# The ternary level of the final weights: three fused VectorE instructions or five GpSimd instructions

## What was changed

Three VectorE instructions go. GpSimd makes the same sum in five instructions, each waiting for the one before: mask, comparison in place, difference, multiplication by the level, sum with the variation. They are issued behind the inverse deviation of block 2. GpSimd's wait ahead of the gather into slot 4 is now for the finished sum. VectorE's largest absolute value waits for that sum as well.

```diff
@@ GpSimd
+            def final_weights():
+                pool.wait_ge(s_wffn, 16)
+                pool.tensor_scalar(sign, ffn_nat, -W_THRESHOLD, None, ALU.is_lt).then_inc(s_sign, 1)
+                pool.wait_ge(s_sign, 1)
+                pool.tensor_scalar(ffn_nat, ffn_nat, W_THRESHOLD, None, ALU.is_gt).then_inc(s_sign, 1)
+                pool.wait_ge(s_sign, 2)
+                pool.tensor_tensor(ffn_nat, ffn_nat, sign, ALU.subtract).then_inc(s_sign, 1)
+                pool.wait_ge(s_sign, 3)
+                pool.tensor_scalar(ffn_nat, ffn_nat, W_LEVEL, None, ALU.mult).then_inc(s_sign, 1)
+                pool.wait_ge(s_sign, 4)
+                pool.wait_ge(s_wvar, 16)
+                pool.tensor_tensor(var_nat, ffn_nat, var_nat, ALU.add).then_inc(s_level, 1)
...
                 if i == 2:
-                    pool.wait_ge(s_sign, 2)
+                    pool.wait_ge(s_level, 1)
...
                 if has(i + 2):
                     inverse_std(i + 2)
+                if i == 0:
+                    final_weights()
@@ VectorE
             for r in range(PAIRS):
                 pair_kv_lo(0, r)
-            dve.wait_ge(s_wffn, 16)
-            dve.tensor_scalar(sign, ffn_nat, -W_THRESHOLD, None, ALU.is_lt).then_inc(s_sign, 1)
             clamp_z(1, 0)
...
             x_lo(2, E)
-            dve.wait_ge(s_sign, 1)
-            dve.scalar_tensor_tensor(sign, ffn_nat, W_THRESHOLD, sign, ALU.is_gt, ALU.subtract)\
-                .then_inc(s_sign, 1)
             odd_difference(2)
...
             reduce_angle(1)
-            dve.wait_ge(s_wvar, 16)
-            dve.wait_ge(s_sign, 2)
-            dve.scalar_tensor_tensor(var_nat, sign, W_LEVEL, var_nat, ALU.mult, ALU.add).then_inc(s_level, 1)
             dve.wait_ge(s_level, 1)
             largest(amax[:, FFN_W:FFN_W + 1], var_nat, s_amax[FFN_W])
             parts(1)
```

## What the kernel has to compute

```python
def reference(x, tok_weight, tok_extra, W_act, W_val, W_rec, weight, variation):
    h = tok_embedding(x, tok_weight, tok_extra)
    h = h + attn(layernorm(h), W_act, W_val, W_rec)     # two-tap products, cummax, complex scan, r ** 4
    x_q = where(ln > 0.33, 0.5, where(ln < -0.33, -0.5, 0))          # ln = layernorm(h)
    w_q = where(weight > 0.2, 0.6, where(weight < -0.2, -0.6, 0))    # 512 x 512
    return h + einsum('bsd,od->bso', x_q, w_q + variation)
```

## Where the time went without the edit

| | before |
|---|---|
| median of 3 runs | 823.08 us (820.14 to 823.22) |
| profiled execution | 824.29 us, span 822.5 us |
| TensorE busy | 786.3 us (96%) |
| VectorE busy | 709.2 us (86%) |
| ScalarE busy | 575.8 us (70%) |
| GpSimd busy | 146.8 us (18%) |
| chain that ended last | TensorE 87%, ScalarE 5%, VectorE 4%, DMA 2% |
| GpSimd's power of 128x4 (L279), 15 times | shortest 1.006, median 1.007, longest 1.947 us |

### Profiler output for the unedited kernel

The page is one execution under the profiler, slowest core; times in us unless marked ns, Lnnn a source line. Parts: engine busy times, 40 slices in busy tenths (PEclk is TensorE's granted clock), DMA queues, the critical chain, the costliest instruction groups (busy, mean ns, idle before and its releaser), DMA issues.

```text
span 822.5 us, 12339 instructions
## 1 busy us (share of the span) xinstructions
PE 786.3 (96%) x4746; PEld 465.3 (57%) x4746; DVE 709.2 (86%) x1145; ACT 575.8 (70%) x580; POOL 146.8 (18%) x114
## 2 busy tenths in 40 slices
PE   1797998999999999999999999999999999999998
PEld 0546474474746647475564747556474655747443
DVE  6699898989889898988888888888988888885897
ACT  4399877787687868586786767678586767856660
POOL 7304203003121212021030201203020020000001
PEclk9999899999999999999999999999999999999999
DMA  8926521419191928346180733709065390903023
GB/s 286 182 52 153 153 53 51 101 30 210 23 198 32 196 35 175 57 111 120 35 197 1 168 64 96 135 11 221 1 138 93 90 141 1 180 1 77 1 78 128
DMA packets 152090, 83.74 MB, mean 102 GB/s; under 512 B 138352, under 2 KB 138480, under 8 KB 152032
## 3 DMA queue, kind: packets, MB, share of 16 engines
q1 hardware_dynamic: 145280, 61.99, 36.3%
q0 software_dynamic: 5664, 18.88, 9.5%
q10 hardware_dynamic: 1088, 2.10, 0.7%
HBM read 24.28 MB, written 16.78 MB: 50 GB/s over the span
## 4 chain that ended last, share of the span: by engine, by line
PE 87%; ACT 5%; DVE 4%; DMA 2%; issue 1%; POOL 0%; DVEq 0%; ACTq 0%; POOLq 0%
PE bank L346 28%; PE bank L407 27%; PE bank L434 18%; PE bank L448 13%; DMA xT_lo<-x_lo 1%; DMA h<-table,rows 1%; DVE kv_lo L1000 1%; ACT chain L600 1%; DVE chain L846 1%; ACT x_hi L531 0%; ACT xe L505 0%; ACT wrec_hi L501 0%; ACT chain L554 0%; ACT L604 0%; ACT r L650 0%
## 5 line engine op out<-in xcount | busy, mean ns | idle before, releaser
L346 PE MATMUL bank<-xT_hi,wact_hi 128*128 128x256 f16 x768 | 115.4, 276 | 8.5 <-DMA xT_hi<-x_hi 6.4
L270 POOL DMA_INDIRECT h<-table,rows x64 | 95.0, 1484 | 150.8 <-DMA out<-h 135.0
L346 PE MATMUL bank<-xT_lo,wact_hi 128*128 128x256 f16 x768 | 115.1, 275 | 4.0 <-DMA xT_lo<-x_lo 4.0
L346 PE MATMUL bank<-xT_hi,wact_lo 128*128 128x256 f16 x768 | 113.8, 273 | 0.0
L434 PE MATMUL bank<-wval_hi,kv_hi 128*128 128x512 f16 x256 | 98.3, 384 | 5.7 <-DVE kv_lo L1000 5.7
L407 PE MATMUL bank<-wrec_hi,xT_hi 128*128 128x512 f16 x384 | 98.6, 380 | 2.1 <-ACT bank L543 1.7
L407 PE MATMUL bank<-wrec_lo,xT_hi 128*128 128x512 f16 x384 | 98.6, 380 | 0.1
L407 PE MATMUL bank<-wrec_hi,xT_lo 128*128 128x512 f16 x384 | 98.6, 379 | 0.0
L434 PE MATMUL bank<-wval_hi,kv_lo 128*128 128x512 f16 x256 | 98.2, 384 | 0.0
L434 PE MATMUL bank<-wval_lo,kv_hi 128*128 128x512 f16 x256 | 98.2, 383 | 0.0
L448 PE MATMUL bank<-wffn_hi,q 128*128 128x512 f16 x256 | 97.2, 380 | 0.0
(11 more groups left out here) (122 smaller groups left out, 1346.4 us busy)
## 6 DMA issues: line engine op xcount, KB each, us to landing
out<-h SPq DMA_DIRECT2D x15, 1024.0 KB, 5.6
xs<-xo SPq DMA_DIRECT2D x16, 448.0 KB, 3.5
chain<-w_act SPq DMA_DIRECT2D x4, 512.0 KB, 5.2
h<-w_rec ACTq DMA_DIRECT2D x4, 512.0 KB, 6.8
h<-table,rows POOLq DMA_INDIRECT x64, 6.3
q<-w_val SPq DMA_DIRECT2D x1, 1024.0 KB, 6.7
h<-w_ffn POOLq DMA_DIRECT2D x1, 1024.0 KB, 6.1
q<-w_var POOLq DMA_DIRECT2D x1, 1024.0 KB, 6.0
```

Of the source, the lines that this page charges most:

```text
L270: pool.indirect_dma_start(h[:, j % SLOTS, t, :], None, table, bass.IndirectOffsetOnAxis(ap=rows[:, TT * j + t:TT * j + t + 1], axis=0),).t ...
L346: ins = pe.matmul(dst.rearrange("p (s t) -> p s t", s=NSEQ), wact[a][:, kind, k, c * P:(c + 1) * P], xT[i % 2][b][:, kind, :, k, :], start ...
```

## Measured

Change in run time: +1.8%.

The change costs 13.9 us, not quite 2%: 835.83 us (median of 5 runs, 834.69 to 838.00) against 821.92 us (5 runs, 820.14 to 823.22), a ratio of 1.0177 with the 95% interval 1.0158 to 1.0196, so the loss is clear of the noise. In the profiled executions the span grows from 822.5 to 835.3 us, by 12.8 us.

What follows compares the result with a forecast made beforehand. TensorE was taken to bound the kernel. VectorE's hold-up of 15 to 18 us, less 2.3 removed, about 1 idle, some 3 slack and about 2 not colliding, made TensorE 7 to 10 us late: 830 us, range 821.5 to 838.

Steps and rivals of the forecast that it cites:

- VectorE's freed time is worth nothing: Three VectorE instructions removed, two of 2.29 and 2.28 us; kv_lo hardly comes forward, freed time becomes idle; gain about nothing.
- GpSimd's passes take 15 to 22 us and end by 113 us, in time: Five GpSimd passes over 128x2048 from 90.1 us, one-input ones 1.9 to 4.5 us each, ending near 106 to 113.
- The passes and VectorE's two-input instructions exclude each other: GpSimd instructions reading SBUF and VectorE's two-input ones block each other; sign: a power took 1.95 us instead of 1.01.
- The hold-up is 15 to 18 us: VectorE, busy almost throughout with two-input instructions, is held up by GpSimd's five passes for 15 to 18 us.
- 2.3 us removed and about 1 us of idle time come off: Deductions from VectorE's hold-up of 15 to 18 us: 2.3 us of removed instructions and about 1 us idle.
- Some 3 us of slack before the sines and 2 of instructions that don't collide come off, so TensorE is 7 to 10 us late: Further deductions from VectorE's hold-up, some 3 and about 2 us, leaving kv_lo and TensorE 7 to 10 us late.
- TensorE meets it at kv_lo: VectorE's lateness reaches TensorE through kv_lo, which comes 7 to 10 us late; TensorE's wait there before was 5.7 us.
- It is not recovered: The 7 to 10 us by which kv_lo and TensorE come late are not made up later in the kernel.

## Afterwards

### Why the forecast of a loss was right, and where its sum was not

The forecast was 830 us, a loss of about 7; measured were 835.83 us, a loss of 13.9. That lies inside the forecast range of 821.5 to 838, but it is twice the loss forecast.

The main cause: a GpSimd pass that reads SBUF, the on-chip memory, held up a VectorE instruction that reads two inputs there. Five passes stretched five VectorE instructions by 18.2 us in all, in a stretch (88 to 117 us) in which VectorE's scans lead, through ScalarE, to TensorE, the engine that sets the time. The same passes on data that nobody uses, added to the kernel before, cost as much (837.70 against 822.23 us); GpSimd fills over 22.16 us in the same place cost nothing (822.34 us).

- *VectorE's freed time is worth nothing.* Right. With the whole level left out, on both engines, the kernel took 822.20 us against 822.23, with an interval of about 2 us to either side. VectorE then waited 3.26 us instead of 0.92 ahead of the product that needs ScalarE's sines: 2.34 us more of idle time, about the 2.28 us of the removed sum.
- *GpSimd's passes take 15 to 22 us and end by 113 us, in time.* The size was wrong, the conclusion right. They took 26.8 us with their gaps and ended at 115.6, because a one-input pass takes 5.4 us by itself and not the 1.9 to 4.5 scaled from a fill and a two-input sum. (15 us from 90.1 on also ends at 105, not at the forecast's 106.) The lateness cost nothing: VectorE came for the result only at 128.96 us.
- *The passes and VectorE's two-input instructions exclude each other.* Right that they collide. The evidence before was one GpSimd power that took 1.95 us instead of 1.01 beside a VectorE sum; after, it is the sum that takes 4.54 us instead of 1.23. The Trainium skill, "SBUF — State Buffer", section "Who interferes with whom", says that a VectorE instruction with two SBUF inputs contends with a GpSimd instruction that reads SBUF and not with one that only writes it. The runs agree on both halves: eight scans took 15.53 us under the passes and 4.90 under the fills. Every VectorE instruction that ran beside a pass had two inputs. The kernel before has one case with a single input: GpSimd's sum of 128x2048 (4.50 us from 30.26) ran beside two of VectorE's maxima, and they took 2.33 us together, as the row below has it; a maximum of that size took 1.22 us with no GpSimd pass beside it (at 21.53 us).

```profile
30.00 2.33 DVE L852 TENSOR_REDUCE chunk_max<-h 128x1 f32<-128x1024 f32 x2
```

- *The hold-up is 15 to 18 us.* It was 18.2, close by luck. The forecast gave no working for the figure beside passes of 15 to 22 us; the passes took 26.5 us without their gaps and held VectorE for two thirds of that.
- *2.3 us removed and about 1 us of idle time come off.* Right up to the sines: with 2.2 us between the starts around the removed comparison, and 0.91 of idle time ahead of block 0's gates that is gone after, 18.2 becomes 15.1. From the start of block 0's kv_lo (the low half of the split that TensorE's value product waits for) to the angle that the sines need, the trace has 35.3 us before and 50.2 after, 14.9 more. The 0.92 us of idle time ahead of the product behind the sines did not come off; it grew to 1.97.
- *Some 3 us of slack before the sines and 2 of instructions that don't collide come off, so TensorE is 7 to 10 us late.* This step failed. From the angle to the sines there were 3.0 us before (114.72 to 117.74) and 1.7 after (128.32 to 130.06): only 1.3 came back, because ScalarE was waiting there to copy a product of TensorE, and TensorE was late as well. The 2 us had nothing to come off: the 18.2 are already only the stretches that happened. From kv_lo of block 0 to the product behind the sines it is then 41.4 us before (79.45 to 120.88) and 55.1 after (78.15 to 133.21), 13.6 more; the medians differ by 13.9. The rows of VectorE (the angle) and ScalarE (the copy and the first instruction of the sines), before and then after:

```profile
113.49 1.23 DVE L976 SCALAR_TENSOR_TENSOR chain<-chain 128x1024 f32<-128x1024 int32 x1
...
115.84 0.58 ACT L538 ACTIVATE bank<-bank 128x512 f32<-128x512 f32 x1 [2.04 <-PE bank L346]
...
117.74 1.06 ACT L623 ACTIVATE chain<-chain 128x1024 f32<-128x1024 f32 x1
```

```profile
127.09 1.23 DVE L992 SCALAR_TENSOR_TENSOR chain<-chain 128x1024 f32<-128x1024 int32 x1
...
128.16 0.58 ACT L554 ACTIVATE bank<-bank 128x512 f32<-128x512 f32 x1 [2.32 <-PE bank L362]
...
130.06 1.06 ACT L639 ACTIVATE chain<-chain 128x1024 f32<-128x1024 f32 x1
```

- *TensorE meets it at kv_lo.* Wrong place. Block 1's kv_lo came 12.3 us later (126.04 to 138.36), but TensorE, late by then too, waited for it no longer than before, 5.7 us; the hole is 10.0 us at the copy of a bank that stands in ScalarE's order behind the exponential of the scans. That is where TensorE meets VectorE's lateness, not its source: with the copy moved ahead, the hole was 14.1 us at the next instructions behind the scans, and the time 840.65 us.
- *It is not recovered.* Right. From the product behind the sines to the end it is 701.6 us before and 702.1 after, and from 150 to 700 us TensorE is busy all the time in both kernels.

TensorE's granted clock, 1.00 of 2.4 GHz in the kernel before from 104 to 125 us, was 0.64 on average in the 10 us in which TensorE stood and 0.61 in the next 4 us, between its two levels, 1.2 and 2.4 GHz; from 118 to 125 us it was 1.00 again. That is no second loss on top: behind its slow products TensorE still waited 1.4 us for ScalarE's sigmoids, so faster ones would have waited longer. The clock fell once more, to a mean of 0.50 from 142 to 144 us, after a wait of 2.1 us for kv_lo. All that came behind the product at 133.21 us, this second fall included, added 0.5 us.

### What to carry to other kernels

Moving a small fused step from a busy VectorE to an idle GpSimd pays only if VectorE's time is on the path, and costs when GpSimd's instructions read SBUF while VectorE, on the path, runs instructions with two inputs there: here each of five passes held one of them up by 3.3 to 4.3 us. Count the stretches, one for each pass, and follow the lateness through every in-order queue behind VectorE; slack that another engine's progress provides goes when that engine is late too. To see whether the freed time is worth anything, leave the step out first: here that gained nothing (822.20 us against 822.23).

### What was not expected of the hardware

- GpSimd's one-input passes over 128x2048 were slower than its two-input ones: alone 5.37 to 5.40 us against 4.04 and 4.08 with float16 operands, and 4.50 for the float32 sum in the kernel before.
- The two engines did not share the loss. Five passes on spare data took 27.5 us under VectorE's work and 24.6 alone, 2.9 more, while VectorE's stretched instructions there lost 17.8.
- The hold was shorter than the pass: 3.3 to 4.3 us of 4.5 to 5.6. VectorE's scans at 98.60 and 99.29 us took 0.66 and 0.69 us, as without passes, while the second pass (94.23 to 99.86 us) still stood in the records.
